# A planned instruction order with 36 weights: nine sections of the work, four batches

## The chip, the cores and the metric

The kernel runs on one core of one Trainium2 chip. The metric is the device time of one execution in microseconds (us). Five engines work side by side, each through its own queue and strictly in the order in which its instructions stand there: TensorE (PE in the profile, its weight loads PEld), VectorE (DVE), ScalarE (ACT), GpSimd (POOL), and SyncE (SP), which only issues DMA transfers. They meet through semaphores.

## The reference, cut to what matters

Input `x` has 4 batches of 512 tokens with 256 channels. Two blocks follow one another. The first is a gated linear recurrence with quantised (ternary weight, 8-bit activation) linear layers and a gated MLP; the second is attention with 16 heads of 16 channels and a GELU MLP. Both are modulated by a conditioning vector per batch, which runs through small layers of its own first.

```
# block 1, per batch
mx = _layernorm(x) * (1 + sc_msa) + s_msa
i = _bitlinear(mx, wi, ni);  f = sigmoid(_bitlinear(mx, wf, nf))
i = silu(i) * (1 - f)
o = _hgrn_scan(i, f)                          # h[t] = f[t] * h[t-1] + i[t]
o = _rmsnorm(o, gn, 1e-05) * silu(_bitlinear(mx, wg, ng))
x = x + g_msa * _bitlinear(o, wo, no_)
mlp_in = _layernorm(x) * (1 + sc_mlp) + s_mlp
gate, y = split(_bitlinear(mlp_in, wm1, nm1))  # 256 -> 2 x 1024
x = x + g_mlp * _bitlinear(silu(gate) * y, wm2, nm2)
# block 2, per batch
h = _layernorm(x) * (1 + scale_msa) + shift_msa
q, k, v = heads(h @ qkv_w.T + qkv_b)
attn = softmax(where(mask, q @ k.T * HD ** -0.5, -1e9))
x = x + gate_msa * ((attn @ v) @ proj_w.T + proj_b)
h = _layernorm(x) * (1 + scale_mlp) + shift_mlp
x = x + gate_mlp * (gelu(h @ fc1_w.T + fc1_b) @ fc2_w.T + fc2_b)
```

## The kernel before

A prologue loads and quantises the weights and computes the modulation vectors. Then the four batches run, each as a graph of small *steps* (one unit of work on one engine, such as eight matmuls into one PSUM bank). Two batches can be under way at a time, since the working memory has two slots (batch i uses slot i mod 2) and x has three rooms.

The steps of a batch, by name. The **mixer**: `stats`, `norm_a`, `norm_b` (layer norm), three branches f, i, g (`z_`, `amax_`, `scale_`, `round_` quantise; `zf`, `zi`, `zg` are transposes on PE, `pf`, `pi`, `pg` the products), `d1`, `td`, `td_` (the scan on DVE), `o`, `w`, `pw`, `add1`, again a layer norm, `m`, then the hidden products `G` and `Y` (8 + 8 units of two matmuls, line 1511, evacuated by ACT at line 1249 and by DVE at line 2011), the row maxima (`amax_y`, line 2027), `ty` (8 units of four transposes, line 1521), `pm`, `add2`, `ln2`. A name with a trailing underscore is the evacuation of that unit from PSUM. The **q, k, v part**: `xt`, `k`, `q`, `v`; q and k are split in three bf16 parts, written to DRAM and read back by SP in another layout (the stacks); `kr`, `ks`, `qr`, `qs` are the rests of that split. **Attention**: `A` (32 units of two score matmuls for the row maxima, line 1550) with `A_` on DVE (line 2045, `negm`), `nm`, `tm`, `nm_in` hand the maxima back through a DMA, `B` (64 score matmuls less the maxima, line 1576) with `B_` on ACT (the exponentials, line 1299), `PV` (16 value products, line 1593), `O_`, `ot`. The **tail**: `a`, `pa`, `add3`, `ln3`, `n`, `fc1` (line 1466, `w_fc`), `fc2` (line 1624, in 8 cuts), `add4`, `out`. PE's plain transposes are line 1442, its quantised products line 1455.

The order of the steps on each engine is not written by hand. `plan()` runs a small list scheduler when the kernel is built: whenever an engine is free, it takes, of the steps whose inputs are ready, the one with the highest `level`. That is the length of the longest chain of steps behind it, each step's assumed time multiplied by `STRETCH`, plus a constant from `RANK`, which is zero for every step before the change. It also hands out the eight PSUM banks. Generators for each engine (`woven`, `steps_of`) then write the instructions in that order, with the waits on semaphores in front of them. On the chip the order is fixed: a step whose input is late holds up everything behind it on its engine.

Of the kernel before, what the change touches and what calls it, by code (L numbers as in the profile page):

```python
# [91 lines left out]
TABLE = {"B_": EXP, "pf_": EXP, "pi_": SILU, "pg_": SILU, "G_": SILU, "fc1_": GELU}  # L92
# [10 lines left out]
STRETCH = 2.0  # L103
RANK = {"mix": (0.0,) * 4, "tail": (0.0,) * 4, "A": (0.0,) * 4, "B": (0.0,) * 4}
# [14 lines left out]
def chain(engine, i, rank):  # L119

    steps = []
    CHAINS.append((engine, steps))

    def step(name, took, *after, n=(), late=0.0):
        key = (i, name, *n)
        STEPS[key] = (engine, *times(engine, name, took, late), [k if isinstance(k[0], int) else (i, *k) for k in after], rank)
        steps.append(key)

    return step
# [8 lines left out]
def mixer_steps(i):  # L138

    rank = RANK["mix"][i]  # L140
    sp, pool, act, pe, vec = (chain(e, i, rank) for e in ("SP", "POOL", "ACT", "PE", "DVE"))
# [12 lines left out]
        chain(e, i, rank) for e in ("POOL",) * 3 + ("DVE",) * 3 + ("PE",) * 3 + ("ACT",) * 3)  # L154
# [62 lines left out]
    gates, squares, hidden, maxes = (chain(e, i, rank) for e in ("ACT", "ACT", "DVE", "DVE"))  # L217
# [37 lines left out]
    values = chain("PE", i, rank)  # L255
# [4 lines left out]
    v_evac = chain("ACT", i, rank)  # L260
    two(v_evac, "v_", 0.6, ("xt_", 1), each=[("v",)])
    for c in range(CT):
        k_rest, q_rest, k_evac, q_evac = (chain(e, i, rank) for e in ("PE", "PE", "ACT", "DVE"))
        k_out, q_out, k_in, q_in = (chain("SP", i, rank) for _ in range(4))
        for part in range(3):
# [17 lines left out]

def attention_steps():
# [15 lines left out]
    for i in range(BATCH):  # L300
        score_max, less_max = RANK["A"][i], RANK["B"][i]
        for k in range(NA):
            g = k // (PER // 2)
            step(pe_a, score_max, (i, "A", k), 0.42, *(stack_in(i, k // (NA // CT)) if k % (NA // CT) == 0 else []), late=0.38)
            step(dve_a, score_max, (i, "A_", k), 1.22, (i, "A", k))
            if k % (PER // 2) == PER // 2 - 1:
                step(dve_n, less_max, (i, "nm", g), 0.43, (i, "A_", k))
                step(turn, less_max, (i, "tm", g), 0.25, (i, "nm", g), late=0.2)
                two_ago = [(i, "nm_in", g - 2)] if g >= 2 else [(i - 1, "nm_in", g + 2)] if i else []
                step(act_m, less_max, (i, "tm_", g), 0.58, (i, "tm", g), *two_ago)  # L310
                step(sp, less_max, (i, "nm_in", g), 0.65, (i, "tm_", g), late=2.0)
        for e in range(NU):
            g, n = e // PER, i * NK + e // HPG
            step(pe_b, less_max, (i, "B", e), 0.22, *([(i, "nm_in", g)] if e % PER == 0 else []), late=0.38)
# [3 lines left out]
            step(act_b, less_max, (i, "B_", e), 0.6, (i, "B", e), *after)  # L318
            if e % HPG == HPG - 1:
                n = e // HPG  # L320
                step(pe_v, less_max, (i, "PV", n), 1.02, (i, "B_", e), *([(i, "v_", 1), (i, "vpad")] if n == 0 else []), late=0.05)
                if n % TT == TT - 1:
                    step(act_o, less_max, (i, "O_", g), 0.6, (i, "PV", n), *([(i, "ot", g - 2)] if g >= 2 else []))
                    step(pe_o, less_max, (i, "ot", g), 0.5, (i, "O_", g), late=0.5)
                    step(dve_o, less_max, (i, "ot_", g), 0.76, (i, "ot", g))


def tail_steps(i):

    rank = RANK["tail"][i]  # L330
    sp, pool, act, pe, vec = (chain(e, i, rank) for e in ("SP", "POOL", "ACT", "PE", "DVE"))
# [19 lines left out]
    sp("out", 0.4, ("add4",), late=5.0)  # L351
# [6 lines left out]
def plan():  # L358
# [46 lines left out]
    def ready(engine, key):
        for k in STEPS[key][3]:
            if k not in done or done[k][STEPS[k][0] != engine] > now + 1e-6:
                return False
        return True
# [15 lines left out]
    while left:  # L425
        moved = False
        for engine in engines:
# [3 lines left out]
            for c in of_engine[engine]:  # L431
                if place[c] == len(CHAINS[c][1]):
# [1708 lines left out]
```

## Time and profile before

| | us |
|---|---|
| median of three runs (774.03 to 778.68) | 776.59 |
| the profiled execution | 776.1 |
| its span, first to last instruction | 774.2 |
| PE busy in it | 576.1 |
| DVE busy | 499.9 |
| ACT busy | 412.0 |
| POOL busy | 144.4 |

Busy times of engines overlap, and no engine is busy all the time, so the totals alone do not tell what a new order is worth. The table of stretches (in the rows below) cuts the span at the first score matmul and the last value matmul of each batch; a stretch of it tells how much each engine worked there and at which mean TensorE clock. A share of 1.00 is 2.4 GHz.

### The profile page before, as it was taken

The page shows a single profiled execution, that of the slowest core. Times are in us where ns is not written, and L with a number is a line of the kernel's source. Part 1 is how long each engine was busy: PE and PEld are TensorE (multiplying, and loading weights), DVE is VectorE, ACT ScalarE, POOL GpSimd, SP SyncE. Part 2 cuts the span into 40 slices and gives each one's busy share as a digit, 9 for nine tenths or more (in the row PEclk, how much of TensorE's full clock was granted, in tenths as well). Part 3 has the DMA queues.
Part 4 walks back from the last instruction along what each step waited for, and adds up shares of the span by engine and source line. Part 5 has one row for each costly group of instructions (what it writes and reads, how often), then busy time and mean ns, then how long its engine had stood idle before and what let it go on. Part 6 is the DMA issues. An engine that isn't in the chain of part 4 may idle for free.

```text
span 774.2 us, 9495 instructions
## 1 busy us (share of the span) xinstructions
PE 576.1 (74%) x3105; PEld 320.7 (41%) x3117; DVE 499.9 (65%) x935; ACT 412.0 (53%) x783; POOL 144.4 (19%) x152
## 2 busy tenths in 40 slices
PE   0247416655578799699998579995669598998997
PEld 0246305524432243364453445852333142335476
DVE  2567478789738978588456797875986355736002
ACT  4688517555251768364776279254226366793220
POOL 1111045323520104011001442223011000002100
PEclk9999857757796999899999689998679799999999
DMA  8994330000043002420003000024111212000001
GB/s 302 418 369 157 114 127 2 1 0 1 2 136 111 2 1 80 123 77 15 0 2 126 1 0 1 1 77 148 44 35 58 68 32 93 3 2 0 0 1 55
DMA packets 26328, 53.95 MB, mean 70 GB/s; under 512 B 3856, under 2 KB 20244, under 8 KB 24360
## 3 DMA queue, kind: packets, MB, share of 16 engines
q1 hardware_dynamic: 25480, 52.53, 19.9%
q10 hardware_dynamic: 800, 0.81, 0.3%
q8 instruction: 26, 0.43, 0.2%
q14 instruction: 22, 0.18, 0.1%
HBM read 44.75 MB, written 8.45 MB: 69 GB/s over the span
## 4 chain that ended last, share of the span: by engine, by line
PE 33%; issue 27%; DVE 16%; DMA 8%; ACT 6%; POOL 3%; DVEq 3%; SPq 2%; POOLq 1%; ACTq 0%
PE ps L1466 7%; PE ps L1624 5%; PE ps L1442 4%; PE ps L1550 4%; PE ps L1455 3%; DVE negm L2045 3%; PE ps L1576 3%; DMA qparts_scratch<-arena 2%; PE ps L1593 2%; DMA kparts_scratch<-arena 2%; SPq L911 2%; PE ps L1511 2%; PE ps L1521 2%; DMA xx<-in_x 1%; DMA arena<-qparts_scratch 1%
## 5 line engine op out<-in xcount | busy, mean ns | idle before, releaser
L2045 DVE TENSOR_REDUCE negm<-ps 128x2 f32<-128x1024 f32 x128 | 153.0, 1219 | 74.7 <-PE ps L1550 74.0
L1299 ACT ACTIVATE arena<-ps 128x512 f32<-128x512 f32 x256 | 136.0, 605 | 54.0 <-PE ps L1576 53.2
L1550 PE MATMUL ps<-arena 97*128 97x512 bf16 x256 | 86.4, 432 | 44.7 <-DMA arena<-qparts_scratch 22.6
L1442 PE MATMUL ps<-ident,arena 128*128 128x128 f32 x320 | 56.2, 329 | 64.9 <-DVE arena L1870 38.3
L1576 PE MATMUL ps<-arena 99*128 99x512 bf16 x256 | 82.7, 396 | 5.7 <-DMA arena<-nmT_room 3.7
L1442 PEld LDWEIGHTS ps<-ident,arena 128*128 128x128 f32 x320 | 46.9, 172 | 78.1 <-issue 30.6
L1593 PE MATMUL ps<-arena 128*32 128x512 f32 x512 | 70.9, 623 | 0.9 <-ACT arena L1299 0.9
L1550 PEld LDWEIGHTS ps<-arena 97*128 97x128 bf16 x256 | 22.5, 102 | 95.4 <-DVE negm L2045 31.6
L1466 PE MATMUL ps<-arena,w_fc 128*128 128x512 f32 x128 | 57.6, 593 | 2.0 <-ACT arena L1185 1.1
L1624 PE MATMUL ps<-w_fc,arena 128*128 128x256 f32 x256 | 57.2, 380 | 0.7 <-ACT arena L1320 0.5
L2074 DVE TENSOR_TENSOR arena<-ps,gates 128x512 f32<-128x512 f32 x16 | 10.9, 688 | 71.2 <-PE ps L1624 57.1
L1624 PEld LDWEIGHTS ps<-w_fc,arena 128*128 128x128 f32 x256 | 48.3, 190 | 8.5 <-issue 0.9
L1576 PEld LDWEIGHTS ps<-arena 99*128 99x128 bf16 x256 | 22.7, 100 | 68.4 <-issue 33.7
L1069 POOL TENSOR_TENSOR arena<-arena,rows 128x1024 f32<-128x1024 f32 x12 | 28.3, 2364 | 66.3 <-DVE arena L2011 66.2
L1116 ACT ACTIVATE xx<-arena 128x2048 bf16<-128x2048 f32 (+4 forms) x25 | 34.4, 1375 | 11.8 <-DMA arena<-in_wa 11.8
L1159 ACT ACTIVATE arena<-arena 128x256 bf16<-128x256 f32 x48 | 19.5, 421 | 39.1 <-DVE arena L1846 38.0
L1169 ACT ACTIVATE arena<-ps 128x512 bf16<-128x512 f32 x40 | 23.0, 601 | 30.8 <-PE ps L1442 30.6
L1455 PE MATMUL ps<-tern_all,arena 128*128 128x256 bf16 x256 | 33.5, 280 | 7.8 <-issue 4.9
L1511 PE MATMUL ps<-tern_all,arena 128*128 128x512 bf16 x123 | 36.4, 425 | 3.5 <-ACT arena L1169 2.2
L1320 ACT ACTIVATE arena<-ps,cols 128x512 f32<-128x512 f32 x32 | 20.7, 695 | 28.7 <-PE ps L1466 28.5
L1466 PEld LDWEIGHTS ps<-arena,w_fc 128*128 128x128 f32 x128 | 23.7, 190 | 27.5 <-issue 25.1
L1266 ACT ACTIVATE arena<-ps,cols 128x512 bf16<-128x512 f32 x24 | 16.5, 693 | 32.6 <-PE ps L1537 20.6
(191 smaller groups left out, 991.0 us busy)
## 6 DMA issues: line engine op xcount, KB each, us to landing
arena<-in_wa SPq DMA_DIRECT2D x4, 2304.0 KB, 22.9
arena<-kparts_scratch SPq DMA_DIRECT2D x48, 128.0 KB
arena<-qparts_scratch SPq DMA_DIRECT2D x48, 128.0 KB
arena<-mod_scratch SPq DMA_DIRECT2D x8, 384.0 KB, 4.9
kparts_scratch<-arena SPq DMA_DIRECT2D x24, 128.0 KB, 2.2
qparts_scratch<-arena SPq DMA_DIRECT2D x24, 128.0 KB, 2.2
arena<-in_wm SPq DMA_DIRECT2D x1, 2048.0 KB, 10.1
xx<-in_x SPq DMA_DIRECT2D x4, 512.0 KB, 8.6
```

The source lines that it names most:

```text
L1069: nc.gpsimd.tensor_tensor(sgate[s][t], y[s][:, t], rows[:, ROWS["nm2"][0]:ROWS["nm2"][1]], ALU.mult).then_inc(yn_ready[s], 1)
L1116: nc.scalar.activation(absjunk[:, c % 2, 0:e - a], flat[:, a:e], ACT.Abs, accum_out=asum[:, c:c + 1]).then_inc(abs_done, 1)
L1299: nc.scalar.activation(PR[s][:, n % 2, j, :], bank_of(i, "B", e), ACT.Exp).then_inc(bank_taken[BANK[i, "B", e]], 1)
L1442: last = nc.tensor.transpose(bank_of(i, name, c)[:, t * P:(t + 1) * P], src[:, t, c * P:(c + 1) * P], ident[:])
L1455: last = nc.tensor.matmul(bank_of(i, name, a)[:, (t % 2) * DIM:(t % 2 + 1) * DIM], xT[:, k, t * P:(t + 1) * P], w[:, k, :], start=k == 0, ...
L1466: last = nc.tensor.matmul(bank_of(i, name, n), w[:, k, n * P:(n + 1) * P], xT[:, k, :], start=k == 0, stop=k == CT - 1)
L1511: last = nc.tensor.matmul(bank_of(i, name, t, h), xq[s][:, 0, c, t * P:(t + 1) * P], tern["wm1"][:, c, at + h * 512:at + (h + 1) * 512], s ...
L1550: last = nc.tensor.matmul(banks_of(i, "A", k)[:, n % 2], QS[s][0:A_ROWS, h, t * P:(t + 1) * P], KS[s][0:A_ROWS, h, :], start=True, stop=True)
L1576: nc.tensor.matmul(bank_of(i, "B", e), KS[s][0:B_ROWS, h, kt * P:(kt + 1) * P], QS[s][0:B_ROWS, h, :], start=True, stop=True).then_inc(ban ...
L1593: last = nc.tensor.matmul(bank_of(i, "O", g)[32 * j:32 * j + 32], V[s][:, kt, g * HPG + j, :], PR[s][:, n % 2, j, :], start=kt == 0, stop= ...
L1624: last = nc.tensor.matmul(bank_of(i, "fc2", a)[:, (t % 2) * DIM:(t % 2 + 1) * DIM], gelu[s][:, k, t * P:(t + 1) * P], w_fc2[:, k, :], star ...
L2045: nc.vector.tensor_reduce(negm[:, s * HG + g, t, j:j + 2], banks_of(i, "A", k), AX.X, ALU.max, negate=True).then_inc(bank_taken[BANK[i, "A ...
```

## The change

All is in the planner and in the semaphores. No step is added, taken away or resized; each engine gets the same instructions in another order.

First, `level` gets a weight that depends on the section a step belongs to and on its batch, 36 integers instead of zeros. A larger weight lets the steps of that section and batch go first.

```
+SECTIONS = {
+    "in": "x_in mods_in stats rstd0 norm_a norm_b ...",
+    "out": "o sso rms1a o_ ssu z_o ... add1 stats1 rstd1 norm1a norm1b",
+    "mlp": "ssx1 z_m amax_m ... m m_ G Y G_ Y_ ssy yn yn3 amax_y amax_y3 rms3 scales3",
+    "down": "round_y round_y2 dscale3 ty ty_ pm pm_ vpad add2 stats2 rstd2 ln2",
+    "qkv": "xt bias1 xt_ k q v ...",
+    "A": "A A_", "B": "nm tm tm_ nm_in B B_ PV O_ ot ot_",
+    "tail": "a a_ pa pa_ add3 stats3 rstd3 ln3 bias2", "tail_mlp": "n n_ fc1 fc1_ fc2 fc2_ add4 out gates_in",
+}
+RANK = {
...
+    "down": [332, -38, 147, 128],
...
+    "tail": [59, -13, 31, 413],
...
+}
-    for key, step in STEPS.items():
-        level[key] += step[4]
+    for key in STEPS:
+        level[key] += RANK[SECTION[key[1]]][key[0]]
```

Second, the times that the planner assumes are altered: `STRETCH` from 2.0 to 2.2, a table load of ACT from 1.3 to 1.5, PE steps 1.3 times longer in the first 130 us of the plan, other times for the DMA steps of q, k and the output, and `pf_` no longer counts as a step that needs another ACT table.

```
-STRETCH = 2.0
+STRETCH = 2.2
-TABLE_LOAD = 1.3
+TABLE_LOAD = 1.5
+ISSUE = 0.6
+SLOW_UNTIL, SLOW = 130.0, 1.3
...
+            if engine == "PE" and now < SLOW_UNTIL:
+                took *= SLOW
```

Third, some semaphores are merged: three small loads at the start share `ld_small`, `raw_free` and `bk_scaled` become `setup_done`, the two stores of mask and gate rows share `rows_stored`; the semaphore of the stacks is split by slot.

```
-        vec.wait_ge(ld_mask, 16)
+        vec.wait_ge(ld_small, 64)
...
-                        pe.wait_ge(stacks_in[k // (NA // CT)], (i + 1) * STACKS)
+                        pe.wait_ge(stacks_in[i % 2][k // (NA // CT)], (i // 2 + 1) * STACKS)
```

Line numbers of the changed kernel lie 23 to 27 higher (line 1550 becomes 1575, 2045 becomes 2068). How the order moves shows at three places.

**PE, batch 1's attention and what follows it.** Before, from the last value product of batch 1 (1593) on: its last output transpose (1604), `a`, `pa` (`w_proj`), batch 2's `m`, its first `G` and `Y` (1511), batch 3's `zf`, more `G` and `Y`, batch 3's `pf`.

```order
L1593 MATMUL ps<-arena 32x512 x4
L1604 MATMUL ps<-ident,arena 128x128 x4
L1442 MATMUL ps<-ident,arena 128x128 x8
L1455 MATMUL ps<-w_proj,arena 128x256 x8
L1442 MATMUL ps<-ident,arena 128x128 x8
L1511 MATMUL ps<-tern_all,arena 128x512 x6
L1442 MATMUL ps<-ident,arena 128x128 x8
L1511 MATMUL ps<-tern_all,arena 128x512 x4
L1455 MATMUL ps<-tern_all,arena 128x256 x8
```

Now, at `PV` 6 of batch 1 (1618): batch 2's `m` (1467) comes, then its `G` and `Y` (1536) between batch 1's `A` (1575) and value products.

```order
L1618 MATMUL ps<-arena 32x512 x4
L1467 MATMUL ps<-ident,arena 128x128 x8
L1587 MATMUL ps<-identb,nmb 8x128 x4
L1575 MATMUL ps<-arena 128x512 x2
L1601 MATMUL ps<-arena 128x512
L1575 MATMUL ps<-arena 128x512 x2
L1629 MATMUL ps<-ident,arena 128x128 x4
L1536 MATMUL ps<-tern_all,arena 128x512 x8
L1618 MATMUL ps<-arena 32x512 x4
L1536 MATMUL ps<-tern_all,arena 128x512 x6
L1575 MATMUL ps<-arena 128x512 x2
L1536 MATMUL ps<-tern_all,arena 128x512 x14
```

The second half of batch 2's mixer, `m` to `pm`, has moved from behind batch 1's attention into it.

**PE, the start of batch 2's attention.** Before: batch 2's first `A` (1550) stands behind batch 3's `G` and `Y` (1511); batch 1's `fc1` and `fc2` have all been done, and batch 2's `v` 1 and rests (1455 with `w_qkv`, 1537) are still to come.

```order
L1466 MATMUL ps<-arena,w_qkv 128x512 x2
L1511 MATMUL ps<-tern_all,arena 128x512 x18
L1550 MATMUL ps<-arena 128x512 x2
L1511 MATMUL ps<-tern_all,arena 128x512 x2
L1537 MATMUL ps<-arena,minus_ident 128x512
L1537 MATMUL ps<-arena,minus_four 128x512
L1455 MATMUL ps<-w_qkv,arena 128x256 x4
L1550 MATMUL ps<-arena 128x512 x2
```

Now: all of batch 2's q, k and v stand ahead of it, then batch 1's `fc1` (1491 with `w_fc`), and the `A` units alternate with the cuts of batch 1's `fc2` (1649) and batch 3's `m` (1467).

```order
L1491 MATMUL ps<-arena,w_fc 128x512 x16
L1562 MATMUL ps<-arena,minus_ident 128x512
L1562 MATMUL ps<-arena,minus_four 128x512
L1575 MATMUL ps<-arena 128x512 x4
L1649 MATMUL ps<-w_fc,arena 128x256 x4
L1467 MATMUL ps<-ident,arena 128x128 x8
L1575 MATMUL ps<-arena 128x512 x2
L1649 MATMUL ps<-w_fc,arena 128x256 x4
L1575 MATMUL ps<-arena 128x512 x4
```

Batch 1's `fc2` and batch 3's `m`, `G`, `Y` have moved from ahead of batch 2's attention into it.

**DVE, the start of batch 0's attention.** Before: batch 0's maxima `A_` (2045) are mixed with batch 1's `Y_` (2011), its row maxima (2027) and batch 0's last q evacuation (2035).

```order
L2045 TENSOR_REDUCE negm<-ps 128x2
L2035 SCALAR_TENSOR_TENSOR arena<-ps,cols,mask 128x512
L2045 TENSOR_REDUCE negm<-ps 128x2 x11
L2053 CAST nmb<-negm 128x4x4
L2054 TENSOR_TENSOR nmb<-negm,nmb 128x4x4
L2045 TENSOR_REDUCE negm<-ps 128x2
L2011 SCALAR_TENSOR_TENSOR arena<-ps,dscale,arena 128x512
L2045 TENSOR_REDUCE negm<-ps 128x2
L2011 SCALAR_TENSOR_TENSOR arena<-ps,dscale,arena 128x512 x2
L2027 TENSOR_REDUCE amax<-arena 128x1
```

Now: batch 1's steps up to its `ty_` (2017) stand ahead, and the maxima (2068) come in two runs.

```order
L1888 TENSOR_TENSOR amr<-amax,rms 128x4
L1889 SCALAR_TENSOR_TENSOR dscale<-amr,dq 128x4
L2058 SCALAR_TENSOR_TENSOR arena<-ps,cols,mask 128x512
L2017 TENSOR_SCALAR arena<-ps 128x512 x4
L2068 TENSOR_REDUCE negm<-ps 128x2 x11
L2076 CAST nmb<-negm 128x4x4
L2077 TENSOR_TENSOR nmb<-negm,nmb 128x4x4
L2068 TENSOR_REDUCE negm<-ps 128x2 x7
```

Four of batch 1's `Y_`, three of its row maxima, `yn3`, its quantisation and its `ty_` have moved from inside batch 0's attention to ahead of it.

## Rows read from the trace of the kernel before

**Rows 1.** The page: busy time of the engines, TensorE's granted clock in 40 slices.
```profile
PE 576.1 (74%) x3105; PEld 320.7 (41%) x3117; DVE 499.9 (65%) x935; ACT 412.0 (53%) x783; POOL 144.4 (19%) x152
PEclk9999857757796999899999689998679799999999
```

**Rows 2.** Busy time by stretch: start:end, length, engines' busy us, clock.
```profile
core 0: us, PE busy (x) PEld busy (x) DVE busy (x) ACT busy (x) POOL busy (x), PEclk, DMA share, GB/s
103.00:233.00 130.00, 72.98 (x354) 52.84 (x358) 98.34 (x207) 63.68 (x161) 51.72 (x45) 0.71 0.07 22
233.00:314.00 81.00, 72.56 (x378) 27.01 (x382) 70.52 (x104) 51.53 (x99) 15.57 (x14) 0.92 0.17 53
314.00:422.00 108.00, 100.86 (x535) 53.20 (x528) 68.42 (x111) 66.25 (x134) 8.83 (x10) 0.97 0.16 48
422.00:532.00 110.00, 85.08 (x400) 56.61 (x396) 83.94 (x171) 58.02 (x127) 39.41 (x36) 0.90 0.11 33
532.00:613.00 81.00, 57.89 (x253) 24.53 (x256) 58.84 (x77) 30.94 (x53) 9.42 (x9) 0.77 0.24 71
613.00:699.00 86.00, 82.65 (x458) 29.80 (x462) 47.04 (x60) 60.53 (x116) 0.00 (x0) 0.95 0.09 29
699.00:774.20 75.20, 65.29 (x252) 43.75 (x244) 17.74 (x38) 15.87 (x24) 7.14 (x6) 0.99 0.04 14
```

**Rows 3.** PE's timeline, waits: start, us, instructions, in brackets idle before and releaser.
```profile
231.88 1.04 PE L1550 MATMUL ps<-arena 97*128 97x512 bf16 x2 [4.87 <-DMA arena<-qparts_scratch]
...
428.82 1.97 PE L1442 MATMUL ps<-ident,arena 128*128 128x128 f32 x8 [4.96 <-DVE arena L2066]
...
443.09 1.97 PE L1442 MATMUL ps<-ident,arena 128*128 128x128 f32 x8 [4.92 <-DVE arena L1870]
...
532.22 1.04 PE L1550 MATMUL ps<-arena 97*128 97x512 bf16 x2 [6.52 <-DMA arena<-qparts_scratch]
...
571.18 1.89 PE L1550 MATMUL ps<-arena 97*128 97x512 bf16 x4 [5.23 <-DMA arena<-qparts_scratch]
...
612.96 1.03 PE L1550 MATMUL ps<-arena 97*128 97x512 bf16 x2 [7.72 <-DMA arena<-kparts_scratch]
```

**Rows 4.** PE's timeline, unbroken runs that price its steps.
```profile
483.18 3.66 PE L1521 MATMUL ps<-ident,arena 128*128 128x128 f32 x32
...
490.04 4.53 PE L1455 MATMUL ps<-tern_all,arena 128*128 128x256 bf16 x40
...
509.09 5.60 PE L1466 MATMUL ps<-arena,w_qkv 128*128 128x512 f32 x12 [1.15 <-ACT arena L1185]
...
515.83 1.89 PE L1455 MATMUL ps<-w_qkv,arena 128*128 128x256 f32 x8
...
521.65 4.05 PE L1511 MATMUL ps<-tern_all,arena 128*128 128x512 bf16 x17
...
740.81 27.79 PE L1624 MATMUL ps<-w_fc,arena 128*128 128x256 f32 x128
```

**Rows 5.** DVE groups of instructions, shapes apart: busy us, mean ns, idle before.
```profile
L2045 DVE TENSOR_REDUCE negm<-ps 128x2 f32<-128x1024 f32 x128 | 153.0, 1219 | 74.7 <-PE ps L1550 74.0
L2011 DVE SCALAR_TENSOR_TENSOR arena<-ps,dscale,arena 128x512 f32<-128x512 f32 x32 | 23.1, 746 | 5.3 <-PE ps L1511 3.0 <-ACT arena L1249 2.0
L2027 DVE TENSOR_REDUCE amax<-arena 128x1 f32<-128x1024 f32 x16 | 19.4, 1213 | 1.3 <-POOL arena L1069 1.0
L1870 DVE TENSOR_SCALAR arena<-arena,qscale 128x256 f32<-128x256 f32 x64 | 18.2, 348 | 0.9
L1994 DVE TENSOR_SCALAR arena<-ps 128x512 bf16<-128x512 f32 x16 | 10.6, 683 | 0.5 <-PE ps L1521 0.4
L1860 DVE SCALAR_TENSOR_TENSOR qscale<-ainv,rlimit 128x4 f32<-128x4 f32 x24 | 7.6, 315 | 2.2 <-POOL rlimit L1027 0.5
L2020 DVE TENSOR_TENSOR arena<-arena,rows 128x1024 f32<-128x1024 f32 x4 | 4.9, 1226 | 0.4
```

**Rows 6.** ACT groups: the exponentials, and a load of a function table.
```profile
L1299 ACT ACTIVATE arena<-ps 128x512 f32<-128x512 f32 x256 | 136.0, 605 | 54.0 <-PE ps L1576 53.2
...
L1249 ACT ACT_TABLE_LOAD x2 | 2.6, 1283 | 0.0
```

**Rows 7.** PE's timeline at the end: batch 3's last output, the first `fc1`.
```profile
701.37 0.60 PE L1604 MATMUL ps<-ident,arena 128*128 128x128 f32 x4
...
711.29 7.11 PE L1466 MATMUL ps<-arena,w_fc 128*128 128x512 f32 x16 [1.15 <-ACT arena L1185]
```

More of the change, by code:

```diff
@@ L116, in times, with chain @@
     return took, late
-def chain(engine, i, rank):
+def chain(engine, i):
     steps = []
@@ L125, in step @@
         key = (i, name, *n)
-        STEPS[key] = (engine, *times(engine, name, took, late), [k if isinstance(k[0], int) else (i, *k) for k in after], rank)
+        STEPS[key] = (engine, *times(engine, name, took, late), [k if isinstance(k[0], int) else (i, *k) for k in after])
         steps.append(key)
@@ L138, in mixer_steps @@
 def mixer_steps(i):
-    rank = RANK["mix"][i]
-    sp, pool, act, pe, vec = (chain(e, i, rank) for e in ("SP", "POOL", "ACT", "PE", "DVE"))
+    sp, pool, act, pe, vec = (chain(e, i) for e in ("SP", "POOL", "ACT", "PE", "DVE"))
     s2 = i - 2
@@ L153, in mixer_steps @@
     rms, pool_i, pool_g, vec_f, vec_i, vec_g, pe_f, pe_i, pe_g, act_f, act_i, act_g = (
-        chain(e, i, rank) for e in ("POOL",) * 3 + ("DVE",) * 3 + ("PE",) * 3 + ("ACT",) * 3)
+        chain(e, i) for e in ("POOL",) * 3 + ("DVE",) * 3 + ("PE",) * 3 + ("ACT",) * 3)
     rms("rms0", 1.76, ("ssx",))
@@ L216, in mixer_steps @@
     two(act, "m_", 0.6, each=[("m",)])
-    gates, squares, hidden, maxes = (chain(e, i, rank) for e in ("ACT", "ACT", "DVE", "DVE"))
+    gates, squares, hidden, maxes = (chain(e, i) for e in ("ACT", "ACT", "DVE", "DVE"))
     for t in range(TT):
@@ L259, in mixer_steps @@
     two(values, "v", 1.7, ("xt_", 1), **wide)
-    v_evac = chain("ACT", i, rank)
+    v_evac = chain("ACT", i)
     two(v_evac, "v_", 0.6, ("xt_", 1), each=[("v",)])
     for c in range(CT):
-        k_rest, q_rest, k_evac, q_evac = (chain(e, i, rank) for e in ("PE", "PE", "ACT", "DVE"))
-        k_out, q_out, k_in, q_in = (chain("SP", i, rank) for _ in range(4))
+        k_rest, q_rest, k_evac, q_evac = (chain(e, i) for e in ("PE", "PE", "ACT", "DVE"))
+        k_out, q_out, k_in, q_in = (chain("SP", i) for _ in range(4))
         for part in range(3):
@@ L290, in attention_steps, with step @@
     engine_of = {id(x): e for e, x in zip(engines, lists)}
-    def step(to, rank, key, took, *after, late=0.0):
+    def step(to, key, took, *after, late=0.0):
         engine = engine_of[id(to)]
-        STEPS[key] = (engine, *times(engine, key[1], took, late), list(after), rank)
+        STEPS[key] = (engine, *times(engine, key[1], took, late), list(after))
         to.append(key)
@@ L374, in plan @@
     left = sum(len(steps) for _, steps in CHAINS)
+    head = [steps[0] for _, steps in CHAINS]
     now, events = 0.0, [0.0]
@@ L400, in plan, with ready @@
                 ends.append(k)
-    for key, step in STEPS.items():
-        level[key] += step[4]
[L405 to L409, printed above, removed]
+    for key in STEPS:
+        level[key] += RANK[SECTION[key[1]]][key[0]]
+    ready_at = [None] * len(CHAINS)
+    def ready(c, engine, key):
+        if ready_at[c] is None:
+            at = 0.0
+            for k in STEPS[key][3]:
+                if k not in done:
+                    return False
+                at = max(at, done[k][STEPS[k][0] != engine or engine == "SP"])
+            ready_at[c] = at
+        return ready_at[c] <= now + 1e-6
     def unit_of(key):
@@ L431, in plan @@
             for c in of_engine[engine]:
-                if place[c] == len(CHAINS[c][1]):
+                key = head[c]
+                if key is None or best and best[0] <= -level[key] or not ready(c, engine, key):
                     continue
-                key = CHAINS[c][1][place[c]]
                 name, rank = key[1], -level[key]
-                if best and best[0] <= rank or not ready(engine, key):
-                    continue
                 if engine == "PE" and unit_of(key):
@@ L501, in plan @@
             place[c] += 1
+            head[c] = CHAINS[c][1][place[c]] if place[c] < len(CHAINS[c][1]) else None
+            ready_at[c] = None
             left -= 1
```

104 lines of the change are left out of this document (52 added, 52 removed), and 4 rows, old and new, of the table SECTIONS.

## The prediction, made before the changed kernel was timed

> **What bounds the kernel now.** I read the page first: PE is busy 74% of the span, more than any other engine, and its granted clock falls below 0.8 in many slices [rows 1]. No engine is full, so the question is where PE stands still and what the others do there. The busy time by stretch answers it [rows 2]. I cut the span at the first score matmul and the last value matmul of each batch and call the seven stretches S1 to S7; 103 us of prologue and first norms lie ahead of S1. S1 (130 us) is batch 0's mixer: PE works 73, DVE 98, a chain of short dependent steps. S2 (81 us) is batch 0's attention, DVE full in its first part. S3 (108 us) is batch 1's attention: PE 100.86, a share of 0.934, clock 0.97. S4 (110 us) lies between the attentions of batches 1 and 2: no scores run, the mixers of batches 2 and 3 and batch 1's tail share it, PE works 85 at clock 0.90 and DVE 84; neither covers the other's waits. S5 (81 us) is the first part of batch 2's attention, PE 57.9 at clock 0.77. S6 (86 us) is the rest with batch 3's attention, PE 82.65. S7 (75.2 us) is the end, where two tails run almost on PE alone.
>
> The waits agree: PE stands 5 us for a batch's outputs and 5 us for a rounding step after batch 1's attention, and 5 to 8 us for the stacks before each attention [rows 3]. So S4 and S5 hold the time that an order could give back: 48 us without PE, and more at a low clock.
>
> **The change, part by part.** All instructions stay; only places move. I price moved PE steps by unbroken runs [rows 4]: a transpose 3.66/32 = 0.114 us, a G or Y matmul 4.05/17 = 0.238, a quantised product 4.53/40 = 0.113, a pass of `fc2` 27.79/128 = 0.217, a pass of `k` or `q` 5.60/12 = 0.467, a pass of `v` 1.89/8 = 0.236. These runs are mostly at full clock, so I also turn a stretch's busy time into full-clock work by its clock.
>
> S1. Ahead of batch 0's attention DVE now has four more Y_ (4 x 0.746), three row maxima (3 x 1.213), one product with a row (1.226), four `ty_` (4 x 0.683) and some 3.3 us of scales and rounding (estimated from 0.315 a small instruction) [rows 5]: 14 us. DVE was idle 32 of 130, so nothing to 14 us is lost; the chain has 24% idle time, so I take 10: S1 becomes 140.
>
> S2. The same 14 us leave a place where DVE bounds: 81 - 14 = 67 at best. ACT's 64 exponentials of 0.605 us [rows 6] make 39, so ACT does not take over. The last maxima must still pass through transposes and a DMA; I take 69, and 74 as the bound at which half of the gain is given back.
>
> S3. In come batch 2's `m` and `ty`, batch 3's `zf` (48 transposes, 5.5), G and Y (32 matmuls, 7.6) and `pm` (32, 3.6): 16.7 us of PE, and on DVE eight Y_ (6.0), eight maxima (9.7), four whole-tile products (4.9), twelve roundings (4.2), `ty_` (2.7) and some 40 short instructions (12, an estimate from 0.3 each): 39 us [rows 4, 5]. PE then has 117.6, DVE 107.4. At S3's own share PE takes 117.6/0.934 = 126. But now two engines are nearly full and each waits for the other at times; at S4's share of 0.773, where both had chains, it is 152. I take 134, nearer to the first, because score work stands between the chain's steps now.
>
> S4. Out go those 16.7 us and, into S5, `fc2` (64 passes, 13.9), batch 3's `m` (0.9) and 28 of its G and Y matmuls (6.7): 21.5; in come batch 2's `v` 1 and four rests, 2.8 (a rest is a 512-column bf16 pass, put at 0.22). Net 35.4. Full-clock work falls from 85.08 x 0.90 = 76.6 to 41.2; at 0.934 that is 44 us, and at S4's own clock and share (85.08 - 39.3)/0.773 = 59. I take 52: `fc1` now stands right before the scores and covers the transfer that cost 6.5 us, while the chain into `fc1` remains.
>
> S5. PE gains 18.7 from S4 and, from S6, batch 3's `k` 1, `q` 1, `v`, rests and some of batch 2's score and value work, 12.3 us: its full-clock work rises from 57.89 x 0.77 = 44.6 to 75.6, DVE's from 58.8 to about 70. At 0.934 this takes 81 us, at its own clock 75.6/0.77 = 98. I take 92: the wait of 5.2 us at 571 goes, since all of q is done early, but the one of 7.7 us before batch 3's attention may stay [rows 3].
>
> S6. 82.65 - 12.3 = 70.4 us of PE work at clock 0.95: 67 at full clock without idle time, 74 with the 3.4 us that are idle now. I take 70.
>
> S7. From batch 3's last output transpose (701.4) to the first `fc1` (711.3) PE is partly idle [rows 7]; batch 2's `a` and `pa` now come earlier and its `fc1` is queued ahead of batch 3's `a`. Of these 10 us I take 3 off: 72; bounds are 68 (7 off) and 76 (nothing gained).
>
> Priced at nothing: two more table loads on ACT at 1.283 us each [rows 6], since ACT works 66 of 108 in S3; the merged semaphores, whose loads are issued ahead of the weights and done in the prologue (if one held DVE up, the start would slip by microseconds); SP's transfers, the same number.
>
> On the clock, the rows show 0.97 where PE worked 0.93 of the time and 0.77 where it worked 0.71 [rows 2]. The Trainium skill, page "TensorE: Matmul & The Clock Gate", section "What's actually happening", says that the throttled clock is the default and that activity lifts it. By that rule S4 and S5, once filled, run at 2.4 GHz and take their low bounds, 44 and 81 us; by their own clocks they take 59 and 98. The rows of S3 speak for the rule, and the low bounds have a chance of their own below.
>
> **The sum.** 103 + 140 + 69 + 134 + 52 + 92 + 70 + 72 = 732 us of span, against 774.2. The profiled execution was 1.9 us over its span, and the median of the runs 0.5 over that: 734 us, 42 below 776.59.
>
> **The rivals.** *The two engines hinder each other* more than I allow: S3, S4 and S5 at their bounds of 152, 59 and 98 give 763 of span, 765 us. For it: S4 had the same mix of loads and reached 0.77. Against: there no score work stood between the chain's steps.
>
> *A mixer step holds the scores up*, and the kernel is slower. PE's queue is strictly in order; where batch 3's `m`, G, `ty`, `pm`, `xt` or `k` stands at its head and waits for DVE, POOL or ACT, the scores behind it wait too, and DVE runs out of maxima. Place: S5, where DVE's Y_ and maxima of batch 3 now come in one block between two `A_`, and S3 likewise with batch 2. Price: if PE in S5 works no larger a share than now, at that clock, 98/0.715 = 137, plus S3 at 152: 732 + 45 + 18 = 795, 797 us. It decides once these waits add more than 42 us to my sum. For it: 48 us of idle PE in S4 and S5 are just such waits. Against: of 108 us in S3, where a mixer and an attention already share PE, 7 are idle.
>
> *The gaps close fully*: S1 135, S2 67, S3 126, S4 44, S5 81, S6 67, S7 70 give 693, 695 us. For it: the clock in S3.
>
> *The order does not matter*: what PE gives back in S4 comes back in S3 and S5 in full, 776 us. It needs the same total of waits at other places; S4's 25 idle us speak against.
>
> **How the numbers follow.** My forecast and its surroundings (708 to 757) get 0.62, the closed gaps 0.12, the hindered engines (757 to 772) 0.13, no effect 0.05, held-up scores 0.08. A measurement of this kernel can tell about 0.5% from no change, 772.7 to 780.5 us. Faster: 0.62 + 0.12 + 0.12 = 0.86; same 0.06; slower 0.08. The range of 80% leaves out half of the closed gaps and most of what is over 768: 703 to 768.
>
> **What would show it.** The stretch between the last value product of batch 1 and the first score of batch 2 should shrink from 110 to about 52 us, and the clock there and in S5 should rise to 0.9 or more. S3 should grow to about 134 with DVE busy some 105. The first score of batch 0 should come at about 243 instead of 232. I am wrong if S3 or S5 grows by over 40 us with PE idle before batch 2's or 3's transposes and G, or if S4 keeps 80 us or more.

## The result, and the profile after

The changed kernel takes 696.69 us (median of four runs, 695.17 to 698.6) against 776.74 us (774.03 to 778.68) beside it: ratio 0.897, 95% interval [0.894, 0.901]. It is 80 us faster, where I had forecast 42, and lies below the low end of my range, 703. The profiled execution took 698.6 us, its span 696.7.

The page of the changed kernel, the rows that answer to [rows 1] and to the first of [rows 5]:

```profile
PE 548.8 (79%) x3106; PEld 307.5 (44%) x3117; DVE 495.0 (71%) x935; ACT 413.1 (59%) x785; POOL 136.6 (20%) x152
...
PEclk9999965695789959999999999999989999999999
...
L2068 DVE TENSOR_REDUCE negm<-ps 128x2 f32<-128x1024 f32 x128 | 150.6, 1216 | 19.8 <-PE ps L1575 19.4
```

The same instructions keep PE busy 27 us less than before, at a mean granted clock of 0.93 instead of 0.88; DVE's wait for score matmuls ahead of its maxima fell from 74.0 to 19.4 us. The busy time by stretch, S1 to S7 (start:end, length, engines' busy us, clock), answers to [rows 2]:

```profile
core 0: us, PE busy (x) PEld busy (x) DVE busy (x) ACT busy (x) POOL busy (x), PEclk, DMA share, GB/s
103.00:236.00 133.00, 73.20 (x398) 52.30 (x402) 111.15 (x226) 71.41 (x174) 52.27 (x50) 0.77 0.07 22
236.00:305.00 69.00, 65.56 (x338) 22.33 (x339) 55.48 (x80) 42.46 (x85) 10.75 (x10) 0.88 0.18 59
305.00:429.50 124.50, 117.82 (x646) 63.85 (x641) 106.69 (x187) 86.08 (x178) 27.05 (x28) 0.99 0.16 51
429.50:475.00 45.50, 41.81 (x198) 27.21 (x197) 38.00 (x89) 31.74 (x74) 13.91 (x16) 1.00 0.31 93
475.00:560.00 85.00, 81.33 (x416) 42.49 (x417) 69.59 (x99) 47.85 (x83) 13.45 (x11) 0.96 0.20 60
560.00:628.00 68.00, 66.68 (x397) 23.39 (x395) 47.84 (x65) 51.82 (x101) 1.65 (x3) 1.00 0.07 23
628.00:696.70 68.70, 62.37 (x240) 42.41 (x236) 11.67 (x23) 16.59 (x24) 5.50 (x4) 1.00 0.04 16
```

| us | S1 | S2 | S3 | S4 | S5 | S6 | S7 |
|---|---|---|---|---|---|---|---|
| before | 130 | 81 | 108 | 110 | 81 | 86 | 75.2 |
| forecast | 140 | 69 | 134 | 52 | 92 | 70 | 72 |
| measured | 133 | 69 | 124.5 | 45.5 | 85 | 68 | 68.7 |

The work moved where I had put it: in S3 PE works 117.82 us (forecast 117.6) and DVE 106.69 (107.4). But every stretch other than S2 is shorter than forecast: all misses have one sign.

What the forecast did not look for is on the queue of SP. Each part of q and k is written to DRAM and read back into the stacks, and the read-back waits on SP for its write to land. SP's waits for that (engine, line <- what it waits for: us in total, times, longest), in the kernel before:

```profile
SPq L911 <- DMA kparts_scratch<-arena: 34.2, 23, 4.2
...
SPq L911 <- DMA qparts_scratch<-arena: 15.2, 9, 2.1
...
SPq L939 <- DMA qparts_scratch<-arena: 8.6, 5, 3.3
```

and in the changed kernel:

```profile
SPq L936 <- DMA kparts_scratch<-arena: 3.8, 4, 1.4
...
SPq L964 <- DMA qparts_scratch<-arena: 3.5, 3, 1.4
...
SPq L936 <- DMA qparts_scratch<-arena: 1.3, 2, 1.1
```

The waits shown sum to 58.0 us before and 8.6 after. PE's waits for the stacks ahead of the scores were 30.3 us in five places before, the four of [rows 3] and this one ahead of batch 1's attention:

```profile
324.76 1.03 PE L1550 MATMUL ps<-arena 97*128 97x512 bf16 x2 [5.96 <-DMA arena<-qparts_scratch]
```

In the changed kernel they are down to one:

```profile
235.97 1.47 PE L1575 MATMUL ps<-arena 97*128 97x512 bf16 x6 [0.52 <-DMA arena<-qparts_scratch]
```

SP's own timeline shows how (start, us, queue, line, transfer). Before, ahead of batch 0's attention, lines 919 and 926 write and 911 reads back:

```profile
213.55 0.32 SPq L919 DMA_DIRECT2D kparts_scratch<-arena  x1
215.25 1.82 SPq L911 DMA_DIRECT2D arena<-kparts_scratch  x3
217.12 0.58 SPq L926 DMA_DIRECT2D qparts_scratch<-arena  x1
219.45 1.75 SPq L911 DMA_DIRECT2D arena<-qparts_scratch  x3
```

Each read-back follows its own write; between the two SP issues nothing, and the next write stands behind them. In the changed kernel, ahead of batch 3's attention (944 and 951 write, 936 reads back):

```profile
548.84 0.58 SPq L944 DMA_DIRECT2D kparts_scratch<-arena  x1
549.46 0.43 SPq L951 DMA_DIRECT2D qparts_scratch<-arena  x1
549.94 0.47 SPq L944 DMA_DIRECT2D kparts_scratch<-arena  x1
550.46 0.44 SPq L951 DMA_DIRECT2D qparts_scratch<-arena  x1
550.94 0.45 SPq L944 DMA_DIRECT2D kparts_scratch<-arena  x1
551.44 0.46 SPq L951 DMA_DIRECT2D qparts_scratch<-arena  x1
551.94 1.12 SPq L936 DMA_DIRECT2D arena<-kparts_scratch  x2
553.11 1.22 SPq L936 DMA_DIRECT2D arena<-qparts_scratch  x2
```

Six writes go out in a row, and when the first read-back comes its write has landed. There are 48 such steps of reading one part back, of one to three transfers each. In the planned order of SP's queue 26 of the 48 stood directly behind their own write before; now 3 do.

### The profile page after: what moved, and what is told of

Read it like the earlier page. It is cut to its first block, busy times and chain, and to the rows that moved or that the text cites. A ratio compares the mean times of both kernels' runs of the same rounds, so it can differ in the third digit from the quotient of the medians.

```text
span 696.7 us, 9498 instructions
## 1 busy us (share of the span) xinstructions
PE 548.8 (79%) x3106; PEld 307.5 (44%) x3117; DVE 495.0 (71%) x935; ACT 413.1 (59%) x785; POOL 136.6 (20%) x152
## 4 chain that ended last, share of the span: by engine, by line
PE 54%; DVE 18%; issue 10%; ACT 6%; DVEq 4%; POOL 3%; DMA 2%; SPq 1%; ACTq 1%; POOLq 1%
PE ps L1491 11%; PE ps L1618 8%; PE ps L1649 7%; PE ps L1601 7%; PE ps L1575 6%; PE ps L1480 5%; DVE negm L2068 4%; PE ps L1467 3%; PE ps L1536 2%; DVE arena L1869 1%; DVE arena L1861 1%; DVE amax L1876 1%; DMA xx<-in_x 1%; DVE arena L1893 1%; PE ps L1396 1%
## 5 line engine op out<-in xcount | busy, mean ns | idle before, releaser
L2068 DVE TENSOR_REDUCE negm<-ps 128x2 f32<-128x1024 f32 x128 | 150.6, 1216 | 19.8 <-PE ps L1575 19.4
L1324 ACT ACTIVATE arena<-ps 128x512 f32<-128x512 f32 x256 | 134.6, 604 | 41.4 <-PE ps L1601 39.9
L1467 PE MATMUL ps<-ident,arena 128*128 128x128 f32 x320 | 48.0, 297 | 56.8 <-DVE arena L1893 42.6
L1601 PE MATMUL ps<-arena 99*128 99x512 bf16 x256 | 80.5, 395 | 1.7 <-ACT arena L1324 1.0
L1575 PE MATMUL ps<-arena 97*128 97x512 bf16 x256 | 75.6, 396 | 6.7 <-DVE negm L2068 3.8
L1467 PEld LDWEIGHTS ps<-ident,arena 128*128 128x128 f32 x320 | 40.5, 154 | 68.0 <-issue 29.3
L1184 ACT ACTIVATE arena<-arena 128x256 bf16<-128x256 f32 x48 | 19.4, 420 | 23.2 <-DVE arena L1869 17.7
L1480 PEld LDWEIGHTS ps<-tern_all,arena 128*128 128x128 bf16 x256 | 25.0, 100 | 15.0 <-issue 7.9
L1536 PE MATMUL ps<-tern_all,arena 128*128 128x512 bf16 x123 | 30.2, 388 | 1.7 <-ACT arena L1194 1.0
```

The source lines that it names most:

```text
L1324: nc.scalar.activation(PR[s][:, n % 2, j, :], bank_of(i, "B", e), ACT.Exp).then_inc(bank_taken[BANK[i, "B", e]], 1)
L1467: last = nc.tensor.transpose(bank_of(i, name, c)[:, t * P:(t + 1) * P], src[:, t, c * P:(c + 1) * P], ident[:])
L1480: last = nc.tensor.matmul(bank_of(i, name, a)[:, (t % 2) * DIM:(t % 2 + 1) * DIM], xT[:, k, t * P:(t + 1) * P], w[:, k, :], start=k == 0, ...
L1536: last = nc.tensor.matmul(bank_of(i, name, t, h), xq[s][:, 0, c, t * P:(t + 1) * P], tern["wm1"][:, c, at + h * 512:at + (h + 1) * 512], s ...
L1575: last = nc.tensor.matmul(banks_of(i, "A", k)[:, n % 2], QS[s][0:A_ROWS, h, t * P:(t + 1) * P], KS[s][0:A_ROWS, h, :], start=True, stop=True)
L1601: nc.tensor.matmul(bank_of(i, "B", e), KS[s][0:B_ROWS, h, kt * P:(kt + 1) * P], QS[s][0:B_ROWS, h, :], start=True, stop=True).then_inc(ban ...
```

## The experiments

All times are medians, with the kernel before timed beside each on the same chip. In the table, "PE waits for stacks" is PE's idle time ahead of scores that ended with a transfer into the stacks, and "SP waits for landing" is SP's time in front of read-backs whose write had not landed, both in us. Stretches of an experiment are cut at its own first scores and last value products; cut in that way the changed kernel has 133.0, 69.6, 124.3, 45.3, 84.7, 68.2, 68.6 us.

| run | us | ratio to before, 95% interval | PE waits for stacks | SP waits for landing |
|---|---|---|---|---|
| before | 774.9 to 777.4 | | 30.3 | 58.0 |
| the change | 696.7 | 0.897 [0.894, 0.901] | 0.5 | 8.6 |
| zero weights | 736.6 | 0.948 [0.945, 0.951] | 3.1 | 12.7 |
| weights, old times | 749.9 | 0.965 [0.962, 0.969] | 29.2 | 48.0 |
| old order, new semaphores | 775.2 | 0.999 [0.996, 1.001] | 29.4 | 57.0 |
| before, read-backs later | 746.5 | 0.965 [0.962, 0.968] | 11.5 | 15.5 |
| change, read-backs at once | 747.9 | 0.965 [0.962, 0.968] | 27.4 | 83.1 |
| change, landing rule undone | 748.5 | 0.961 [0.958, 0.964] | 26.7 | 49.3 |
| change, DMA times undone | 708.4 | 0.910 [0.908, 0.912] | 2.3 | 2.3 |

**The weights alone, the times alone, the semaphores alone.** Theory 1 was that the weights' order makes the whole gain, theory 2 that the altered times and the semaphores carry a good part of it. The first run sets all weights to zero:

```
-    "in": [244, 69, 19, 98],
...
+    "in": [0, 0, 0, 0],
+    "out": [0, 0, 0, 0],
...
```

> The changed kernel with all 36 weights at zero; the altered planner times and the merged semaphores stay. Its order puts 78 us of full-clock PE work between the attentions of batches 1 and 2 and 44 into the first part of batch 2's attention, as the order before did (76 and 43); with the weights it is 42 and 75. Theory 1, the weights' order makes the gain: 765 to 785 us, and the clock in those two stretches stays at 0.90 and 0.77. Theory 2, the altered times and the semaphores carry a good part of it: under 750 us.

The second keeps the weights and puts the old times back, all but `STRETCH`, and with them the old rule for when a transfer counts as done:

```
...
-TABLE_LOAD = 1.5
+TABLE_LOAD = 1.3
...
-SLOW_UNTIL, SLOW = 130.0, 1.3
+SLOW_UNTIL, SLOW = 0.0, 1.0
...
-            k_out(f"k{part}_out", ISSUE, (name, c), n=(c,), late=("DMA", 0.35, 1.1))
+            k_out(f"k{part}_out", 0.37, (name, c), n=(c,), late=("DMA", 0.35, 2.2))
...
-            after_of[before].append((k, step[0] != STEPS[before][0] or step[0] == "SP"))
+            after_of[before].append((k, step[0] != STEPS[before][0]))
...
-                at = max(at, done[k][STEPS[k][0] != engine or engine == "SP"])
+                at = max(at, done[k][STEPS[k][0] != engine])
```

> The 36 weights with the planner times of before (table loads, the 1.3 for early PE steps, the DMA steps of q, k and the output), STRETCH alone left at 2.2. PE's work by stretch is nearly that of the changed kernel (40 and 75 us of full-clock work in S4 and S5 against 42 and 75; 110.6 in S3 in both). Theory 1, what counts is the amount of work that lies in each stretch: 692 to 712 us. Theory 2, the times matter beside the weights: over 730 us.

The third has zero weights and all of the old times, `STRETCH` too:

```
-STRETCH = 2.2
+STRETCH = 2.0
...
```

> Weights zero and the planner times of before: every engine's order is that of the kernel before, and only the merged and split semaphores are new. Theory 1 and my prediction, which priced them at nothing: 773 to 780 us, no difference that can be measured. Theory 2: at least 1% below 776 us. The loss that I had bounded, DVE held up at the start by the shared load semaphore: above 780 us.

Measured: 736.6, 749.9 and 775.2 us. The semaphores do nothing that can be measured, as priced. Theory 1 falls on the first two: without weights 40 us of the 80 are there although the work by stretch is nearly that of before, and with the weights but the old times only 27 are. Theory 2 holds in both its ranges (under 750, over 730), for the times and not for the semaphores; why the times matter it does not say. So the amount of work in a stretch does not tell its time: the second run has nearly the same work in S3 as the changed kernel and takes 140.8 us there instead of 124.3. What sets the first two runs apart in the trace is the stacks: PE waits 3.1 us for them with zero weights and 29.2 with the old times. That made theory 3: the new times gain by SP's order.

**SP's order alone.** A few lines after the plan shift only the read-backs on SP's queue; the planned orders of PE, DVE, ACT and POOL stay as they were, step for step. In the kernel before, later:

```
 plan()
+for key in WHEN:
+    if key[1] in ("k0_in", "k1_in", "k2_in", "q0_in", "q1_in", "q2_in"):
+        WHEN[key] += 2.5
```

> The kernel before, with one edit: on SP's queue each read-back of a part of q or k into the stacks is sorted 2.5 us later, so that the writes of the next parts are issued first instead of standing behind a read-back that waits for its own write to land. The orders of PE, DVE, ACT and POOL are those of the kernel before. Theory 3, new after the first runs: PE's waits for the stacks (30.3 us in five places before, 0.5 in the changed kernel, 3.1 with zero weights, 29.2 with the old times) come from SP's order, and the altered times gain by that alone: the waits fall below 10 us and the time is 740 to 758 us. Rival, the gain with zero weights (40 us) came from the other engines' order: 770 to 780 us.

In the changed kernel, each right behind its own write:

```
 plan()
+for i, name, *n in list(WHEN):
+    if name in ("k0_in", "k1_in", "k2_in", "q0_in", "q1_in", "q2_in"):
+        WHEN[(i, name, *n)] = WHEN[(i, name[:2] + "_out", *n)] + 0.01
```

> The changed kernel, with the opposite edit: on SP's queue each read-back stands right behind its own write, as it mostly did before. All other engines keep the changed order. Theory 3: PE's waits for the stacks come back, 20 to 40 us, and the time is 715 to 740 us. Rival, with the weights the stacks have slack and SP's order no longer matters: 694 to 702 us.

Measured: 746.5 us, 28 less than before, with the waits for the stacks at 11.5 us, slightly over the 10 expected; 7 of the 48 read-backs still stand directly behind their write. And 747.9 us, 51 more than the changed kernel, outside the expected 715 to 740 on the far side. That SP's order costs this much is shown by both runs, the rivals fall, and the price with the weights is larger than I expected. The second run's order is harsher than that of the kernel before, since all 48 stand behind their write and not 26. SP's timeline of the second run, ahead of batch 3's attention:

```profile
604.72 1.12 SPq L940 DMA_DIRECT2D arena<-kparts_scratch  x2
605.88 0.58 SPq L955 DMA_DIRECT2D qparts_scratch<-arena  x1
608.38 1.12 SPq L940 DMA_DIRECT2D arena<-qparts_scratch  x2
609.54 0.58 SPq L948 DMA_DIRECT2D kparts_scratch<-arena  x1
611.78 0.48 SPq L940 DMA_DIRECT2D arena<-kparts_scratch  x1
612.30 0.58 SPq L955 DMA_DIRECT2D qparts_scratch<-arena  x1
614.59 0.48 SPq L940 DMA_DIRECT2D arena<-qparts_scratch  x1
...
616.34 0.68 SPq L986 DMA_DIRECT2D arena<-nmT_room  x1
```

From the start of a write to the start of its read-back pass 2.2 to 2.5 us (609.54 to 611.78, 605.88 to 608.38), of which the issue itself is 0.58; in the rest SP stands still, and the next write stands behind it. The last row is the maxima's own transfer, last in the queue. PE's timeline of the same run pays for it (waits in brackets):

```profile
241.73 2.74 PE L1579 MATMUL ps<-arena 97*128 97x512 bf16 x6 [5.92 <-DMA arena<-qparts_scratch]
...
335.30 1.03 PE L1579 MATMUL ps<-arena 97*128 97x512 bf16 x2 [5.53 <-DMA arena<-qparts_scratch]
...
501.45 1.89 PE L1579 MATMUL ps<-arena 97*128 97x512 bf16 x4 [10.38 <-DMA arena<-qparts_scratch]
...
594.61 1.89 PE L1579 MATMUL ps<-arena 97*128 97x512 bf16 x4 [5.60 <-DMA arena<-qparts_scratch]
...
618.48 1.89 PE L1605 MATMUL ps<-arena 99*128 99x512 bf16 x4 [11.22 <-DMA arena<-nmT_room]
```

Together they are 38.7 us, where 51 were lost. The busy time over S1 to S7 holds the rest; first the changed kernel, then this run:

```profile
sum 593.70, PE 508.77 PEld 273.98 DVE 440.41 ACT 347.95 POOL 124.58; mean PE 72.68 PEld 39.14 DVE 62.92 ACT 49.71 POOL 17.80
sum 643.70, PE 520.98 PEld 280.59 DVE 441.32 ACT 348.96 POOL 125.03; mean PE 74.43 PEld 40.08 DVE 63.05 ACT 49.85 POOL 17.86
```

Of the 50 us between the spans PE is idle for 37.8 more, about its waits for SP, and busy for 12.2 more with the same matmuls, at a lower clock (in S4 0.93 instead of 1.00, in S6 0.89 instead of 1.00). So the waits on SP cost a second time through PE's clock.

The Trainium skill, page "DMA: Bandwidth & Descriptors", section "Two DMAs through the same engine are not ordered", has the issuing engine wait for the first transfer's semaphore ahead of a dependent one. The kernel does so before and after, and the rows show what that wait costs where it stands right behind the write, and that with other writes in between nearly all of it is gone.

**Which planner edit sorts SP.** The two lines by which SP counts its own earlier transfer as done only when it has landed, undone:

```
-            after_of[before].append((k, step[0] != STEPS[before][0] or step[0] == "SP"))
+            after_of[before].append((k, step[0] != STEPS[before][0]))
...
-                at = max(at, done[k][STEPS[k][0] != engine or engine == "SP"])
+                at = max(at, done[k][STEPS[k][0] != engine])
```

> The changed kernel without the two planner lines by which a step of SP counts an earlier SP step as done only when its transfer has landed; weights and all other times stay. SP's order then again puts many read-backs right behind their writes. Theory 3: PE's waits for the stacks are 15 to 40 us again and the time is 715 to 750 us. Rival, the DMA times alone had sorted SP: 694 to 705 us.

The DMA times of q and k undone, the rule kept:

```
-            k_out(f"k{part}_out", ISSUE, (name, c), n=(c,), late=("DMA", 0.35, 1.1))
+            k_out(f"k{part}_out", 0.37, (name, c), n=(c,), late=("DMA", 0.35, 2.2))
...
-            k_in(f"k{part}_in", ISSUE * n, (f"k{part}_out", c), n=(c,), late=("DMA", 0.5 * n, 1.8))
+            k_in(f"k{part}_in", ISSUE * n, (f"k{part}_out", c), n=(c,), late=("DMA", 0.5 * n, 2.0))
...
```

> The changed kernel with the DMA times of before (issue 0.37, landing 2.2 and 2.0 us) but with SP's landing rule and the weights. SP issues the writes in groups as in the changed kernel. Theory 3: waits for the stacks under 6 us, 694 to 712 us. Rival, the times are what matters: above 720 us.

Measured: 748.5 and 708.4 us. The rule carries it: without it the read-backs directly behind their write are 23 of 48 again, PE waits 26.7 us for the stacks, and the run lands on that with all read-backs at once and on that with all the old times (749.9). The plans of the other engines change with it too; that SP's order alone makes such a difference, the run before showed. The DMA times are worth 12 us, 10 of them in S6 (78.2 instead of 68.2). That is not SP's waiting, which is down to 2.3 us there; it was not followed further.

**What the weights do.** One planner rule keeps the second half of batch 2's mixer out of batch 1's attention:

```
     def ready(c, engine, key):
+        if key == (2, 'm', 0) and (1, 'PV', 15) not in done:
+            return False
```

> The changed kernel with one rule more in the planner: batch 2's m may not go ahead of batch 1's last value product, so the second half of batch 2's mixer falls back behind batch 1's attention. S3 then loses 15.6 us of PE work and 27 of DVE's. From m to the first score batch 0 alone took 67 us in the kernel before, a chain. Theory 1, score work must stand between the chain's steps: S3 takes 104 to 110 us, S4 67 to 80, the total is 703 to 720. Rival, the two engines hinder each other where both are nearly full, so that taking the mixer out of S3 gives back as much as S4 then costs: 690 to 699, S3 under 100.

Measured: 737.4 us, S3 105.6, S4 90.6. The direction is theory 1's, but S4 costs more than my 67 to 80, and S6 grows by 9 as well, so the total is far over 720. It is as slow as with zero weights (736.6): holding back this one move, with what the planner then moves beside it, costs as much as dropping all the weights. S4 of that run, where in the changed kernel PE worked 41.81 of 45.50 us at 1.00:

```profile
409.00:499.60 90.60, 62.33 (x304) 41.17 (x301) 58.63 (x125) 47.16 (x97) 26.72 (x25) 0.86 0.09 27
```

The other move, batch 1's `fc2` among batch 2's scores:

```
+        if key == (2, 'A', 0) and (1, 'fc2', 1, 3) not in done:
+            return False
```

> The changed kernel with one planner rule more: batch 2's first score waits for the end of batch 1's fc2, so 14 us of PE passes go back from S5 ahead of batch 2's attention. Theory 1: S4 grows by 13 to 16 us to about 60, S5 falls to what DVE's 70 us and PE's 61 need, 74 to 80, the total is 700 to 712; the clock in S5 stays over 0.9. Rival, the clock: with PE less filled, S5 runs at 0.77 to 0.85 as before and takes over 80 us, the total is over 712.

Measured: 710.6 us, S4 60.8, S5 78.9, both as theory 1 had them; only the clock in S5 fell further than I said, to 0.87. So this move, again with what the planner shifts beside it, is worth 14 us.

**Which engine bounds, and the clock.** Work was doubled, once on each engine, in the attentions of batches 1 and 2 of the changed kernel:

```
+                    if i in (1, 2) and k % 4 == 0:
+                        nc.vector.tensor_reduce(again[:, (i - 1) * 8 + k // 4], banks_of(i, "A", k), AX.X, ALU.max, negate=True)
```

> The changed kernel with every fourth row maximum of batches 1 and 2 done twice (into a spare tile): 8 times 1.216 = 9.7 us more of DVE in S3 and in S5, nothing else. Theory PE, that PE alone bounds S3 and S5 (shares 0.946 and 0.957) and DVE's 106.5 of 124 us only fit beside it: S3 and S5 grow by 0 to 3 us each, the total is 696 to 702. Theory of the prediction, that two nearly full engines hinder each other: S3 grows by 5 us or more, the total is 703 to 716.

```
-                    for n in (2 * k, 2 * k + 1):
+                    for n in (2 * k, 2 * k + 1) * (2 if i in (1, 2) and k % 4 > 0 else 1):
```

> The changed kernel with 24 of the 32 pairs of score matmuls for the maxima of batches 1 and 2 done twice: 48 times 0.216 = 10.4 us more of PE in each attention. Theory PE: S3 and S5 grow by 9 to 12 us each, the total is 714 to 722. Theory of the prediction: with DVE also nearly full S3 grows by more than it is given, 13 us or more, and S5 by about 10; a DVE bound instead would take the added work in its gaps, 0 to 4 us.

Measured: 707.5 and 714.3 us. S3 of the first and of the second run, by stretch:

```profile
305.90:436.00 130.10, 119.13 (x643) 63.67 (x641) 115.50 (x196) 87.40 (x179) 27.15 (x28) 0.99 0.15 48
```

```profile
304.10:436.80 132.70, 126.88 (x693) 69.15 (x689) 107.01 (x186) 86.41 (x178) 27.05 (x28) 0.99 0.16 47
```

DVE's 9.7 us lengthen S3 by 5.8 and S5 by 4.9, which is in the range of the prediction's theory; PE's 10.4 lengthen them by 8.4 and 7.8, nearer to theory PE. Neither has it whole: about three quarters of PE's added time shows and about half of DVE's. So PE bounds these stretches most, and the two do hold each other up, though no more than leaves S3 at a PE share of 0.946.

Last, PE work added to the kernel before, in S5, with every score matmul for batch 2's maxima done twice:

```
-                    for n in (2 * k, 2 * k + 1):
+                    for n in (2 * k, 2 * k + 1) * (2 if i in (2,) and True else 1):
```

> The kernel before with every score matmul for the maxima of batch 2 done twice: 64 times 0.216 = 13.8 us of full-clock PE work more in S5, where PE was busy 58 of 81 us at a clock of 0.77. Theory clock, that S5 was long because PE ran at the lower level: the clock there rises to 0.9 or more and S5 takes 74 to 84 us, the total is 768 to 780. Rival, that S5 was long for its waits (stacks, maxima) and the clock only follows: S5 takes 84 to 95 us, the total is 779 to 790.

```profile
534.00:617.30 83.30, 69.73 (x317) 30.40 (x320) 59.37 (x77) 31.28 (x53) 8.68 (x9) 0.85 0.24 69
```

Measured: 781.9 us, ratio 1.006 [1.0035, 1.0085], S5 83.3 (80.8 before, cut alike) at a clock of 0.85. The result lies between the theories: the clock rises from 0.77 with PE's busier stretch, and most of the 13.8 us vanish in gaps, but S5 gets no shorter. By itself this does not decide, since work and clock rose together. The run of the kernel before with its read-backs later does more. Its S5:

```profile
516.20:589.20 73.00, 57.48 (x255) 24.46 (x255) 58.64 (x77) 31.19 (x54) 9.44 (x9) 0.77 0.25 76
```

There S5 is 7.8 us shorter with the same work and the same clock, 0.77: what went is waiting, such as the 7.72 us ahead of batch 3's scores [rows 3], now 1.06. So a good part of S5's length before came from waits on SP, and the higher clock, with more work, did not shorten it.

## Why the prediction was wrong

*The direction, the moved work and the shrinking of S4* were right. PE's and DVE's work in S3 came out within 1 us of the forecast. S4 and S5 came out at 45.5 and 85 us, near the low bounds of 44 and 81, and their clocks rose from 0.90 and 0.77 to 1.00 and 0.96. The Trainium skill, page "TensorE: Matmul & The Clock Gate", section "What's actually happening", says that activity releases the throttled clock, and the trace agrees. Moving work in is not enough, though: with all read-backs at once the same work lies in S4 and S5, at 0.93 and 0.94, and they take 55.9 and 93.1 us.

*The step that failed* is "Priced at nothing: ... SP's transfers, the same number". The number is the same, but their order is not, and the prediction did not follow SP's queue: it saw the waits of 5 to 8 us for the stacks in [rows 3], took one as covered by `fc1`, one as gone "since all of q is done early", and let the others stay. What SP's order is worth, measured alone, is 28 us in the old order of the other engines, and 51 in the new one against a queue with all read-backs at once. The miss is 37 us. The diff held the cause, two planner lines that mention "SP" beside the constants; the description of the change above tells of the altered times and not of these two lines.

With the read-backs at once and all else changed, the stretches are 138.7, 73.4, 130.5, 55.9, 93.1, 83.6 and 68.5 us, against 140, 69, 134, 52, 92, 70 and 72 in the forecast. S1, S3 and S5 lie within 3.5 us of it. For S3 that is luck: its margin was put down to PE and DVE hindering each other, while in this run a wait of 5.53 us for the stacks makes up most of the 6.2 us by which S3 is longer than in the changed kernel. In S5 the forecast had let one wait of 7.7 us for the stacks stay, and here it is 5.60. S6 is 13.6 us over.

*S1* was to grow by 10 us for 14 us of new DVE work and grew by 3. The term was not far off; SP's order hid it. With the read-backs at once the first score comes at 241.7 us, and it came at 231.9 in the kernel before; with the writes grouped it comes at 236.0, and at 229.2 in the kernel before with its read-backs later. Like against like, the new order of S1 costs 7 to 10 us, and SP's order gives 3 to 6 of them back.

*S3, S4 and S5* missed by 9.5, 6.5 and 7 us; the read-backs at once give back 6.2, 10.6 and 8.4 of them. In S3 the hindering was also priced too high: 134 us was 8 more than S3's old PE share of 0.934 asks for, and the share came out at 0.946.

*S6 and S7* missed by 2 and 3.3. S7 is 68.5 or 68.6 us in all runs with the weights but one (67.0) and 74.5 or 74.6 in all runs without them, whatever SP does. It is a term of mine that was too small: about 6 of the 10 us are gone instead of 3.

*The rivals.* "The gaps close fully" (695 us) is nearly what happened, stretch by stretch within 4 us. But it named only the clock for it, and the clock of the same work fell back where SP's waits returned; that the number fits is in part luck. It had a chance of 0.12, and half of that lay out of the range. "A mixer step holds the scores up" did not occur: PE's waits behind DVE in S3 and S5 are three single ones over 1 us, the longest 2.2. "The two engines hinder each other" is true in part, and already in the share.

*What stays open.* The weights gain 27 to 29 us where SP's read-backs stand behind their writes, and 40 where all the new times are in. SP's order gains 28 without the weights and 51 with them. That the two help each other is measured; why was not tried. Nor was it separated what the zero-weight run gains beyond the 28 us of SP's order, nor what the new times do beside the landing rule: the DMA times are worth 12 us without more waiting on SP, and the table load, the slower early PE steps and the time of the output were only undone together with the rule.

## What to carry to other kernels

When a planner's rules change, compare the order of every queue, the DMA-issuing one too, even where the number of transfers stays: a transfer that waits for the one just before it on an in-order queue blocks all that follow. Follow each wait of a busy engine for a DMA back through the issuing queue, before it is put down to data that come late. And the work that lies in a stretch is only a floor for its time: nearly the same S3 work took 124, 131, 137 and 141 us in four of these runs.

## What the runs showed beside this

A write and its dependent read-back, issued back to back, took 2.2 to 2.5 us from start to start on the issuing queue, of which 0.58 was the issue. In the kernel before such waits added up to 58 us on an engine that the page's line of busy times does not list. And the same matmuls kept PE busy 576.1 us before and 548.8 after, so about a third of the 80 us is PE's higher clock; it rose as waits went and work moved in, and with SP's waits put back 12 us of that were lost again.
